# Attention and the stage behind it in one block, with the places of the group ahead first in the last group's turn

## What was changed

The two stages become one block: each engine runs its part of attention and then its part of the stage behind it. The buffers of the later stage lie over attention's at places whose last use is over by then (`again` covers the operands of the scores, `hT` and `latT` the projections' inputs, and the four PSUM tensors are shared), and waits on attention's semaphores guard the first use of each. SyncE issues the output weights, the rows and tokens of group 0 and the gains of batch 0 before the last pair's row scales. TensorE projects tile 0 of group 0 before the last two transposes of attention, and tile 1 before its last product with the values. The gains of the other batches are loaded one by one.

On GpSimd the token names of a group are written just before that group's scatters, where they used to be written ahead of the second reciprocal root, behind a wait for scatters. On VectorE, in the turn of the last group (7), the gates and places of group 6 come ahead of the normalising of group 7, and not behind it.

```diff
+            again = sb("again", [P, 16 * T], ctx=mem)
+            p_s = [ps(f"p_s{k}", T, mem) for k in range(2)]
...
+            with nc.Block() as block:
+                @block.sync
+                def _(sp):
+                    attention[0](sp)
+                    behind[0](sp)
...
 # attend, SyncE
                 both(sp, body)
+                early_loads(sp)
                 spread_scales(NP - 1)
 # attend, GpSimd
                 both(pool, body)
-                for k in range(2):
-                    pool.wait_ge(y_out[k], DMA * NP // 2)
 # attend, TensorE
                 both(pe, body)
+                early_tile(pe, 0)
                 turn(NP - 1, UNITS - 2)
                 values(NP - 1, 1, QT - 2)
                 turn(NP - 1, UNITS - 1)
                 pe.wait_ge(invT_copied, NP - 1)
                 turn_scales(NP - 1)
+                early_tile(pe, 1)
                 values(NP - 1, 1, QT - 1)
 # after
+    def load(sp, g):
+        b, half = g // GB, g % GB
+        if half == 0:
+            for k in range(2):
+                sp.wait_ge(taken["y_out"][k], DMA * PAIRS // 2 * (b + 1))
...
+    def early_loads(sp):
+
+        sp.wait_ge(taken["s_done"], UNITS * (NP - 1))
+        sp.dma_start(w_o[:, :, :], wo.rearrange("(a p) n -> p a n", p=P)).then_inc(o_in, DMA)
+        for c in range(2):
+            sp.wait_ge(taken["qk_ready"][1][c], 12 * DMA * NP // 2)
+        load(sp, 0)
+        sp.wait_ge(taken["projected"], 4 * NP)
+        load_gains(sp, 0)
+    def early_tile(pe, j):
+
+        if j == 0:
+            pe.wait_ge(taken["max_done"], UNITS * NP - 1)
+            pe.wait_ge(o_in, DMA)
+        project(pe, 0, (j,))
 # after, GpSimd
                 for g in range(GROUPS):
                     rsqrt(g, 0)
                     if g > 1:
                         send(g - 2, range(EARLY, TOP * G))
-                    name_rows(g)
                     rsqrt(g, 1)
                     times_gain(g)
                     if g > 0:
+                        name_rows(g - 1)
                         send(g - 1, range(EARLY))
                 send(GROUPS - 2, range(EARLY, TOP * G))
+                name_rows(GROUPS - 1)
                 send(GROUPS - 1, range(TOP * G))
 # after, TensorE
-                project(0, range(G))
+        project(pe, 0, (2, 3))
 # after, VectorE
                     if g > 0:
                         choose(g - 1)
+                    if g == GROUPS - 1:
+                        gates(g - 1)
+                        places(g - 1)
                     ffn_input(g)
-                    if g > 0:
+                    if 0 < g < GROUPS - 1:
                         gates(g - 1)
                         places(g - 1)
+                    if g > 0:
                         start_output(g - 1)
                     offsets(g)
```

More of the change, by code:

```diff
@@ L88, in inc, with __init__, take @@
         return self.base + self.k
+class Cutter:
+    def __init__(self, tile):
+        self.tile, self.at = tile, 0
+    def take(self, n):
+        self.at += n
+        assert self.at <= self.tile.shape[-1]
+        return self.tile[:, self.at - n:self.at]
 def over(ap, axis, count):
@@ L161, in block_kernel @@
         bias1 = channels[:, 2 * E * KC:2 * E * KC + E * FC].rearrange("p (e f) -> p e f", f=FC)
+        arena = sb("arena", [P, E * FC * C])
+        w_all = arena[:, :].rearrange("p (e n) -> p e n", e=E)
+        w_in = sem("w_in")
         with ExitStack() as mem:
@@ L166, in block_kernel @@
             opening(nc, sb, ps, sem, locals())
[L167 to L176, removed]
+            with ExitStack() as first:
+                qk = [sb(f"qk{k}", [P, 3, 2, T], F32R, ctx=first) for k in range(2)]
+                parts = sb("parts", [P, 2, 2, T], F32R, ctx=first)
@@ new lines, in block_kernel @@
+            again = sb("again", [P, 16 * T], ctx=mem)
+            p_s = [ps(f"p_s{k}", T, mem) for k in range(2)]
+            p_t = ps("p_t", 2 * 512, mem)
+            p_y = ps("p_y", 512, mem)
+            p_p = ps("p_p", 512, mem)
+            taken = {n: sem("a_" + n) for n in ("s_done", "max_done", "y_copied", "invT_copied", "pT_act", "pT_dve", "projected")}
+            taken["y_out"] = [sem(f"a_y_out{k}") for k in range(2)]
+            taken["qk_ready"] = [[sem(f"a_qk_ready{k}{c}") for c in range(2)] for k in range(2)]
@@ new lines, in block_kernel @@
+            shared = (arena, qk, parts, again, p_s, p_t, p_y, p_p, taken)
+            behind, early_loads, early_tile = after(
+                nc, sb, sem, mem, shared, xf, outf, y_d, wo, wg, w2, w_all, w_in, rows_d, hT, latT, ident, mhalf,
+                before_me, ones_bf, iota_e, base_e, mod_d, counts, idb, pad, iota_t, steps, tri8, plan_e, plan_r)
+            attention = attend(nc, sb, sem, mem, shared, wq, wku, v_d, y_d, r_d, hT, latT, ident, causal,
+                               early_loads, early_tile)
@@ new lines, in block_kernel, with _ @@
+            with nc.Block() as block:
[3 more added lines that the diff above has]
+                    behind[0](sp)
+                @block.gpsimd
+                def _(pool):
+                    attention[1](pool)
+                    behind[1](pool)
+                @block.tensor
+                def _(pe):
+                    attention[2](pe)
+                    behind[2](pe)
+                @block.scalar
+                def _(act):
+                    attention[3](act)
+                    behind[3](act)
+                @block.vector
+                def _(dve):
+                    attention[4](dve)
+                    behind[4](dve)
@@ L179, in opening @@
+        experts(nc, sb, ps, sem, w1, w_all, w_in, rows_d, gain_d, outf, b2, ident, bias1, norm_g, norm_b,
+                plan_e, plan_r)
 def opening(nc, sb, ps, sem, v):
@@ new lines, in attend, with both, half, column @@
+def attend(nc, sb, sem, mem, shared, wq, wku, v_d, y_d, r_d, hT, latT, ident, causal, early_loads, early_tile):
+    arena, qk, parts, again, p_s, p_t, p_y, p_p, taken = shared
+    q_s = [qk[k][:, 0, :, :] for k in range(2)]
+    k_a = [qk[k][:, 1, :, :] for k in range(2)]
+    k_b = [qk[k][:, 2, :, :] for k in range(2)]
+    high = parts[:, 0, :, :]
+    low = parts[:, 1, :, :]
+    w_q = sb("a_wq", [P, 2, KC, P], ctx=mem)
+    w_k = sb("a_wk", [R, 2, P], ctx=mem)
+    cut = Cutter(arena)
+    prob = cut.take(4 * T).rearrange("p (a t) -> p a t", a=4)
+    probT = cut.take(4 * T).rearrange("p (i h j c) -> p i h j c", i=2, h=2, j=QT)
+    vals = cut.take(2 * T).rearrange("p (k j n) -> p k j n", k=2, j=QT)
+    scor = cut.take(2 * T).rearrange("p (h t) -> p h t", h=2)
+    yT = cut.take(2 * T).rearrange("p (k t) -> p k t", k=2)
+    scales = cut.take(T)
+    nmax = sb("a_nmax", [P, 2, UNITS], ctx=mem)
+    rsum = sb("a_rsum", [P, 2, UNITS], ctx=mem)
+    rinv = sb("a_rinv", [P, UNITS], ctx=mem)
+    rinvT = sb("a_rinvT", [UNITS, P], ctx=mem)
+    spot = sb("a_spot", [P, 4], ctx=mem)
+    w_ready = [sem(f"a_w_ready{k}") for k in range(2)]
+    v_ready = [sem(f"a_v_ready{k}") for k in range(2)]
+    qk_ready = taken["qk_ready"]
+    y_out = taken["y_out"]
+    projected = taken["projected"]
+    high_done = sem("a_high_done")
+    low_done = sem("a_low_done")
+    s_done = taken["s_done"]
+    max_done = taken["max_done"]
+    exp_done = sem("a_exp_done")
+    t_done = sem("a_t_done")
+    pT_act = taken["pT_act"]
+    pT_dve = taken["pT_dve"]
+    pv_done = sem("a_pv_done")
+    y_copied = taken["y_copied"]
+    inv_done = sem("a_inv_done")
+    invT_done = sem("a_invT_done")
+    invT_copied = taken["invT_copied"]
+    scales_out = sem("a_scales_out")
+    scales_in = sem("a_scales_in")
+    scaled = sem("a_scaled")
+    QK = 12 * DMA
+    NA, ND = ACT_BEFORE[NR], DVE_BEFORE[NR]
+    def both(eng, body):
+        body(0, 0)
+        body(1, 1)
+        with eng.Fori(1, NP // 2 - 1) as m:
+            body(2 * m, 0)
+            body(2 * m + 1, 1)
+        body(NP - 2, 0)
+        body(NP - 1, 1)
+    def half(n, k):
+        return n // 2 if isinstance(n, int) else (n - k) // 2
+    def column(n):
+        return (n // PAIRS) * T
+    def is_first(n):
+        return isinstance(n, int) and n == 0
+    def is_last(n):
+        return isinstance(n, int) and n == NP - 1
+    def sync(sp):
+        def load_weights(n, k):
+            p = n % PAIRS
+            need(sp, projected, 4 * (n - 1))
+            sp.dma_start(w_q[:, k, :, :], wq[:, ds(p * P, P)].rearrange("(k p) n -> p k n", p=P)).then_inc(w_ready[k], DMA)
+            sp.dma_start(w_k[:, k, :], wku[:, ds(p * P, P)]).then_inc(w_ready[k], DMA)
+        def load_values(n, k):
+            p = n % PAIRS
+            need(sp, pv_done, QT * (n - 1))
+            sp.dma_start(vals[:, k, :, :], v_d[ds(column(n), T), ds(p * P, P)].rearrange("(j p) n -> p j n", p=P)).then_inc(v_ready[k], DMA)
+        def lay_out(n, k, c):
+            lo, hi = slice(0, D), slice(D, P)
+            col = slice(c * 512, (c + 1) * 512)
+            def move(dst, src):
```

(239 more changed lines are left out.)

1051 lines of the change are left out of this document (367 added, 684 removed).

## The computation

```python
x = L0_attn_x                                   # (4, 1024, 256)
mod = (_silu(L0_c) @ L0_wmod).reshape(4, 6, 1, -1)
sa, ca, ga, sb, cb, gb = (mod[:, i] for i in range(6))
# ga and gb are kept at least 0.25 away from zero
h = _layernorm(x) * (1 + ca) + sa
latent = h @ w_kv_down                          # 256 -> 128
k, v = split(latent @ w_kv_up)                  # 128 -> 2 * 1024
q = h @ w_q                                     # 256 -> 1024
att = softmax(causal(q @ k.T * 64 ** -0.5))
x = x + ga * ((att @ v) @ w_out)                # 1024 -> 256
h = _layernorm(x) * (1 + cb) + sb
w, idx = top_k(h @ Wg, 2); w = softmax(w)
normed = (h - mean) * rsqrt(var + EPS) * gamma[e] + beta[e]
out_e = relu(normed @ W1[e] + b1[e]) @ W2[e] + b2[e] + h
x = x + gb * sum(w_e * out_e over the chosen two)
```

## The kernel as it stood

| what | before |
|---|---|
| time, median of 3 runs | 1942.2 us (1939.91 to 1944.02) |
| time of the profiled execution | 1940.65 us |
| its span | 1939.0 us |
| TensorE busy, share of the span | 1810.4 us, 93% |
| VectorE busy | 1101.2 us, 57% |
| ScalarE busy | 832.8 us, 43% |
| GpSimd busy | 424.0 us, 22% |
| mean granted TensorE clock | 0.967 |

### Profiler output for the unedited kernel

One profiled execution on the slowest core, in us unless ns is written; L12 is line 12 of the kernel. 1 busy time (PEld: TensorE's weight loads), 2 busy tenths in 40 slices (PEclk: granted clock), 3 DMA queues, 4 the chain that ended last, 5 costly groups with the idle time before them and its releaser, 6 DMA issues. The chain is left out here.

```text
span 1939.0 us, 46375 instructions
## 1 busy us (share of the span) xinstructions
PE 1810.4 (93%) x13484; PEld 1479.1 (76%) x13485; DVE 1101.2 (57%) x3467; ACT 832.8 (43%) x2023; POOL 424.0 (22%) x484
## 2 busy tenths in 40 slices
PE   6979999999999999999999993998189999999997
PEld 3438777777777777777777783887189999999997
DVE  5526676767666666666666661688533333333332
ACT  2326666666666666666666661222111111111111
POOL 1000101010101010101010101277524334334333
PEclk9979999999999999999999996999599999999999
DMA  4675565757575757565656545478577777777774
GB/s 155 242 205 126 146 161 139 165 133 172 125 175 128 172 133 167 138 162 143 157 137 162 142 110 163 162 229 278 184 211 201 197 197 198 201 191 204 195 194 118
DMA packets 240453, 330.56 MB, mean 170 GB/s; under 512 B 24256, under 2 KB 159276, under 8 KB 240272
## 3 DMA queue, kind: packets, MB, share of 16 engines
q1 hardware_dynamic: 213312, 279.02, 52.1%
q0 software_dynamic: 21312, 42.98, 11.1%
q10 hardware_dynamic: 5776, 7.93, 1.2%
HBM read 173.05 MB, written 57.03 MB: 119 GB/s over the span
## 5 line engine op out<-in xcount | busy, mean ns | idle before, releaser
L821 DVE CUSTOM_DVE_ANT_0 a_s<-a_ps,causal 128x640 f32<-128x640 f32 (+7 forms) x512 | 385.6, 753 | 304.0 <-issue 238.0
L775 ACT ACTIVATE a_p<-a_s,a_nmax 128x640 f32<-128x640 f32 (+7 forms) x512 | 398.7, 779 | 59.2 <-DVE a_nmax L821 51.8
L700 PE MATMUL a_ps<-a_ka,a_q 128*128 128x512 f32 (+2 forms) x768 | 352.4, 459 | 0.7 <-DMA a_kb<-a_low 0.7
L715 PE MATMUL a_pt<-ident,a_p 128*128 128x128 f32 x2304 | 336.6, 273 | 0.1
L729 PE MATMUL a_py<-a_pT,a_v 128*64 128x128 f32 x4608 | 308.1, 278 | 0.9 <-issue 0.9
L788 ACT COPY a_pT<-a_pt 128x512 f32<-128x512 f32 (+3 forms) x448 | 191.4, 457 | 256.7 <-PE a_pt L715 256.7
L715 PEld LDWEIGHTS a_pt<-ident,a_p 128*128 128x128 f32 x2304 | 272.3, 141 | 27.4 <-issue 0.6
L662 POOL TENSOR_TENSOR a_yT<-a_yT,a_scales 128x1024 f32<-128x1024 f32 x32 | 75.2, 2351 | 981.9 <-DMA a_scales<-row_scales 981.9
L729 PEld LDWEIGHTS a_py<-a_pT,a_v 128*64 128x64 f32 x4608 | 246.3, 136 | 43.7 <-issue 43.0
L1454 ACT ACTIVATE e_hT<-e_ph,channels 128x128 f32<-128x128 f32 x284 | 81.0, 368 | 461.2 <-PE e_ph L1414 461.2
L1414 PEld LDWEIGHTS e_ph<-e_xT,e_w 128*128 128x128 f32 x2272 | 266.1, 193 | 7.1 <-DVE e_xT L1467 2.3
(11 more groups left out here) (158 smaller groups left out, 1671.9 us busy)
## 6 DMA issues: line engine op xcount, KB each, us to landing
e_w<-in_L_ffn_W_dram SPq DMA_DIRECT2D x71, 1024.0 KB, 8.4
values<-b_v SPq DMA_DIRECT2D x32, 512.0 KB, 2.9
a_v<-values SPq DMA_DIRECT2D x32, 512.0 KB, 4.3
a_q<-a_high SPq DMA_DIRECT2D x128, 128.0 KB, 3.3
a_q<-a_low SPq DMA_DIRECT2D x128, 128.0 KB, 3.2
a_ka<-a_high SPq DMA_DIRECT2D x128, 128.0 KB, 2.9
a_ka<-a_low SPq DMA_DIRECT2D x128, 128.0 KB, 2.9
a_kb<-a_high SPq DMA_DIRECT2D x128, 128.0 KB, 2.5
```

Source lines behind the costliest of these rows:

```text
L700: mm = pe.matmul(p_s[h][:, at:at + w], q_s[k][:, h, i * P:(i + 1) * P], keys[:, h, at:at + w], start=(part == 0), stop=(part == 1))
L715: mm = pe.transpose(p_t[at % 2][:, (j % 4) * P:(j % 4 + 1) * P], prob[:, u % 4, j * P:(j + 1) * P], ident[:, :])
L775: act.activation(prob[:, u % 4, 0:w], scor[:, u % 2, 0:w], ACT.Exp, scale=-1.0, bias=nmax[:, k, u:u + 1], accum_out=rsum[:, k, u:u + 1]).t ...
L821: dve.tensor_tensor_reduce(out=scor[:, h, 0:w], in0=p_s[h][:, 0:w], in1=causal[:, T - w:T], scale=-SCALE, scalar=3e38, op0=ALU.add, op1=AL ...
```

## Measured

The edit saved 1.2% of the run time.

The changed kernel takes 1916.95 us (median of 4 runs, 1914.56 to 1920.14), the kernel before beside it 1941.06 us. The ratio is 0.9878, 95% interval 0.9854 to 0.9902: 1.2% faster. The forecast was 1909 us, with a range of 1900 to 1920.

What follows compares the result with a forecast made beforehand. The prediction took the kernel to be bound, where the change acts, by a handover from attention to the next stage, not by an engine. 1942.2 - 27 (handover) - 6 (last groups) = 1909 us, range 1900 to 1920.

Steps and rivals of the forecast that it cites:

- the handover: Between attention's last matmul and the next stage's first projection: loads issued earlier bring the third tile forward, gaining 26 to 30 us, taken as 27.
- The loads of 2 MB: Output weights and first half of the attended rows, ahead of other loads: 8 to 12 us, where they took 15.5.
- the size of two tiles: First two early projection tiles on TensorE, run before the rest of attention: about 4 us together.
- the stall: TensorE, working in order, meets the first early tile near 1171.5 us and waits there for loads until 1177 to 1181.
- the third tile: Projection on TensorE after two early tiles and about 6 us of attention: at 1187 to 1191 us, before at about 1217.
- Six us for the last groups: Last groups on GpSimd and VectorE: waits removed, less the cost of placing group 6 first, net 6 us gained.
- two waits on scatters: Last groups: GpSimd's 5.54 us before the reciprocal root and a second wait of 2.79 us both go.
- placing group 6 first: VectorE in the last groups: costs about 1.8 us, but then the scatters run without a break.
- The way to a slower time: Early tile delays attention's tail, clock falls, second group's loads come late, scatters queue: 1948 us; slower given 0.02.

## Review

### Why the prediction was right in direction and too high in gain

**The main cause of the outcome is the join, and it was named.** The forecast said that the handover between attention and the next stage bounds the kernel there: TensorE ran its last attention matmul at 1175.98 to 1177.95 us and the first projection only at 1207.73, because the loads were issued behind the barrier at 1192.24. With both reorderings undone and only the join left, the kernel takes 1917.09 us against 1936.74, ratio 0.9895: 20 us less. The changed kernel, with the reorderings, takes 1916.95 us against 1941.06, ratio 0.9878: 24 us less, where 33 were forecast. It lies 8 us above the forecast of 1909 us and inside the range. From GpSimd's multiplication of the last but one pair to the normalised rows of group 0 the time fell from 59.29 to 38.48 us.

**The loads of 2 MB were allowed 8 to 12 us.** They took 11.85 us, at the upper end. TensorE, which was to stand until 1177 to 1181 us, stood until 1178.55 in an execution that was 2.2 us ahead. That TensorE works in order, so that a tile put ahead holds up what is behind it, was right: it idled 9.44 us with 5.6 us of attention left behind that tile. The Trainium skill, "PSUM — Partial Sum Buffer", section "Engine vs sequencer instructions", has it that matmuls start and complete in program order; the trace agrees.

**The step that failed is the size of two tiles, "about 4 us".** These are the first two tiles of the output projection, which TensorE now takes ahead of the end of attention. They took 9.8 us: 6.2 for the first, at a granted clock of 0.54 after the stall, and 3.6 for the second at 1.00. The trace of the kernel before had the price: 74 of these matmuls took 18.53 us, so 4.0 us for the 16 of one tile, and from the first of them (1207.73) to VectorE's taking of the first two tiles (1217.33) it was 9.6 us, also after a long idle time. The forecast took less than half of that. With that the third tile came at 1193.91 and not at 1187 to 1191, although this execution was 2.2 us ahead, and the handover gave 20.8 us instead of 27. The 5.8 us by which the two tiles were priced too low are nearly all of that.

**The forecast saw the stall but did not ask what it would cost to leave the tile out.** With the early loads kept and TensorE finishing attention first, the kernel takes 1909.33 us, ratio 0.9855 to the kernel before (1936.74). From GpSimd's multiplication to the normalised rows of group 0 it needs 29.33 us, 9.2 less than the changed kernel and 7.3 to 9.0 less than the three kernels that keep the early tile and have one or both reorderings undone, and it is 6.1 to 7.8 us faster than those three. The early loads gain; the early tile costs. That its time is the forecast's 1909 us is chance: the forecast counted on the early tile.

**Six us for the last groups were 3.3 in the stage, by another split.** The forecast had two waits on scatters, of 5.54 and 2.79 us, fall away and VectorE lose 3.63 us of idle time and some 2 of a slowed operation. They did fall away, and the turn from group 6 to 7 went from 21.95 to 19.10 us. But groups 0 to 6 gained nothing: 110.90 us before, 111.28 after, and 109.74 with the join alone. The turns were uneven before (16.1, 17.7, 20.8, 17.7, 19.7 and 18.9 us) and are even now (17.2, then 18.8 to 18.9 each): the long ones became shorter, the short ones longer. VectorE's rows by line, from 1215 to 1345 us, show where its time went, first with the join alone, then in the changed kernel (in each row the busy time and the mean in ns, then the idle time before it and what ended it):

```profile
L1250 DVE TENSOR_TENSOR hT<-latT,again 128x1024 f32<-128x1024 f32 x7 | 10.8, 1543 | 0.2
L1257 DVE TENSOR_SCALAR latT<-hT,c_mv,c_rstd 128x256 f32<-128x256 f32 x28 | 10.1, 423 | 1.2 <-POOL c_rstd L1071 1.1
L1270 DVE SCALAR_TENSOR_TENSOR c_nb<-c_mv,c_rstd 128x4 f32<-128x4 f32 x7 | 9.7, 1390 | 8.7 <-POOL c_rstd L1071 8.4
```

```profile
L1251 DVE TENSOR_TENSOR hT<-latT,again 128x1024 f32<-128x1024 f32 x7 | 14.0, 2007 | 0.2
L1258 DVE TENSOR_SCALAR latT<-hT,c_mv,c_rstd 128x256 f32<-128x256 f32 x28 | 10.5, 437 | 7.9 <-POOL c_rstd L1071 7.9
L1271 DVE SCALAR_TENSOR_TENSOR c_nb<-c_mv,c_rstd 128x4 f32<-128x4 f32 x8 | 3.4, 425 | 1.1 <-POOL c_rstd L1071 1.1
```

The wait for GpSimd's second reciprocal root fell from 8.7 to 1.1 us, but the wait for the first one, ahead of the normalising, rose from 1.2 to 7.9; and the small operation behind the root gained 6.3 us, but the residual add, which now often starts beside GpSimd's multiplication, lost 3.2.

With GpSimd's order alone undone the last turn takes 23.83 us, with VectorE's alone undone 18.79; so the last turn's gain is that of GpSimd's order. The forecast 1.8 us for placing group 6 first was right only where VectorE still had its wait for the root (2.1 us); in the changed kernel the places fill a wait of 1.55 us, which stands there when they come later, and cost 0.3. From group 0 to the last scatter both orders together bring 2.7 us over the join alone (162.11 against 159.43), but the measured times do not tell the orders apart: 1917.09, 1916.77 and 1915.42 us for neither, for VectorE's alone and for GpSimd's alone, with overlapping intervals.

**A cost that was not foreseen: 2.7 us at the end of the block.** From the last scatter to the first load of the experts it was 8.32 us before and is 11.06 after. The four other kernels with the two stages joined have 10.84 to 10.86, so it comes with the join, not with the orders. It is not the scatters themselves: the last ones land a median 2.6 us after their issue in both kernels. What grew is SyncE's wait in the closing meeting of the engines (us in total, times, longest), before and after:

```profile
SPq L984 <- PEq L984: 7.1, 1, 7.1
```

```profile
SPq L199 <- PEq L199: 10.8, 1, 10.8
```

Of these 3.7 us, 0.9 are SyncE coming to the meeting earlier, measured from the last scatter. What in the joined block makes the rest is not settled; no run took it apart.

**The sum.** Forecast 33 us; less 6.2 at the handover, 2.7 in the last groups, 2.7 at the end of the block and 1.1 in the experts' stage makes 20.3, and the 2.2 us that this execution was ahead before the change acts make 22.5, the difference of the spans. The last two are no effect that a run ties to the change: the experts' stage took between 535.7 and 538.7 us in the six profiled executions, and the five joined ones were 1.0 to 4.0 us ahead of the one before at that mark.

The way to a slower time that the forecast named, with a stall, a fallen clock, late loads of the second group and queued scatters together, came true in its first two parts only; TensorE waited only 1.15 us for the second group's loads, and the scatters ran in the old rhythm.

### What to carry to other kernels

When two stages are joined, issue the second one's loads early but put its first matmuls where the loads have landed: on an engine that works in order, work pulled forward ahead of ready work delays that ready work by the whole wait, and here the clock fell in that wait too. Price the pulled-in piece from the rows by the count of its instructions, not by feel. A wait taken out of one place can return in another, as VectorE's wait for GpSimd's roots did here; compare the period of the loop over several turns before booking the gain.

### What the runs showed of the hardware

VectorE's add of two 128x1024 operands in SBUF takes 1.22 us alone and 2.27 us when it starts inside a multiplication of GpSimd: it began at 1328.15 and ended at 1330.42, GpSimd's multiplication ended at 1329.33, and from there to its end are 1.1 us. So it made next to no headway until GpSimd was through. A 128x4 operation of VectorE with two operands in SBUF takes 0.15 us in the changed kernel and 2.31 us with the join alone, where it starts at 1328.09, right behind the start of a multiplication of GpSimd that takes 2.33 us from 1328.04. The Trainium skill, "SBUF — State Buffer", section "Who interferes with whom", states that a VectorE instruction with two SBUF inputs contends with a GpSimd instruction that reads SBUF; the trace agrees.

TensorE's clock fell to 1.2 GHz in an idle time of 9.44 us and not in one of 2.14 us: the granted clock behind them was 0.54 and 1.00. In the three kernels that keep the early tile and have one or both reorderings undone it also fell, in idle times of 6.43, 7.96 and 8.66 us.
